# A four-layer preconditioned image stack on one core: the inverse transform by kx moved beside the transform by ky in TensorE's order

## The chip, the cores and the metric

One NeuronCore of a Trainium2 chip runs the whole program. The metric is device time in microseconds (us), the median of three executions. The kernel has TensorE (PE; its weight loads are listed apart as PEld), VectorE (DVE), ScalarE (ACT), GpSimd (POOL), and SyncE (SP), which issues every DMA. Each of these engines runs its own program in order; they meet only at semaphores.

## What is computed

The input is a batch of four images of 128 channels and 256 x 256 pixels. Four layers follow, each of the form x + layer(groupnorm(x)): a Fourier layer on 32 x 32 modes with a channel mix, a Fourier layer on 64 x 33 modes with four heads, a two-dimensional convolution by state-space kernels, and linear attention.

```python
x = x + _L0_conv_ref(_gn(x), L0_conv_weight, L0_conv_fc_w, L0_conv_fc_b)
x = x + _L1_conv_ref(_gn(x), L1_conv_weight_real, L1_conv_weight_imag, L1_conv_bias)
x = x + _L2_conv_ref(_gn(x), L2_conv_D, L2_conv_A_re0, ...)
x = x + _L3_conv_ref(_gn(x), L3_conv_q_w, L3_conv_q_b, ...)
```

The part that matters here: layers 0 and 1 are both worked out in the modes, so what they add to x is known as a small set of Fourier modes per image and channel. The third layer is a convolution along the rows and one along the columns with a kernel of its own for each channel; both are written as products with Toeplitz matrices.

## The kernel before

The program runs in stages, one after the other: the state-space kernels, the forward transform of x, the two layers in the modes, the convolution stage (`toeplitz_layer`, line 1149), the small matrices of the attention, and the attention itself (`attend`, line 1691).

The convolution stage goes over the 128 channels, two channels (`SETS`) in a turn, and over the four images of each: `NIMG` = 8 images a turn, 64 turns, 512 images in all. An image here is one channel of one batch element. For each image:

- `modes_by_kx` (lines 1295 to 1311), for two images at once, so on even k alone: 12 matmuls (L1308) that take the modes of a pair of images back along kx. Each fills 32 columns of the array (128x32 weights) and one of four groups of 32 partitions of a PSUM bank. ACT (`keep_rows`, L1375) and DVE (`low_of_rows`, L1415) take the result out as a float16 number and its rest, `rows`.
- `modes_by_ky` (lines 1313 to 1334), again for a pair, on even k: 12 matmuls on `rows` (L1328) and four on a constant term (L1332), each on 64 rows of the array, give the field of both images. DVE adds the field to x (`add_field`, L1431) and so makes `v`.
- POOL scales `v` (`norm`, L1265 into `v_norm`), ACT rounds it to float16 (`split_v`, L1386), POOL takes the rest (`low_of_v`, L1280 into `u`). POOL also makes `v_skip` (`skip`, L1265).
- `along_h` (lines 1336 to 1348): 12 matmuls of 128x128 (L1345) of `u` with the Toeplitz matrix. ACT (`keep_mid`, L1393) and DVE (`low_of_mid`, L1438) take the result out as `mid`.
- `along_w` (lines 1350 to 1360): 12 matmuls of 128x128 (L1357) of `mid` with the other Toeplitz matrix. DVE (`add_up`, L1449) adds it to `v_skip` and sums it, ACT sums its squares (`square`, L1401). After the fourth image of a channel, DVE moves the sums to their place (`x_sums`, L1456), which waits for that square.

The order on each engine is written by hand: `side_by_side` (line 142) runs a list of steps in every period k, each with a lead; a step with lead 3 works in period k on image k + 3. The steps of a period are issued in the order of the list. On PE the list is line 1362. A step for pairs does nothing in the periods where its image has an odd number. So an even period is kx, h, w and an odd one h, ky, w in the order before. POOL's list is low_of_v (2), skip (1), norm (3); ACT's keep_rows (4), keep_mid (1), split_v (3), square (0); DVE's add_field (3), low_of_rows (4), low_of_mid (1), add_up (0).

The modes of a channel for the next turn are loaded by SP (`load_modes`, L1207) after the kx matmuls have used the buffer; `modes_by_kx` waits for them at the first image of a channel (line 1301). It also waits until its PSUM buffer, one of two, has been taken out two pairs ago (line 1303). `modes_by_ky` waits for `rows` of its pair and for `v` of the pair before (lines 1320 and 1322).

Of the kernel before, what the change touches and what calls it, by code (L numbers as in the profile page):

```python
# [125 lines left out]
def start(eng, *sems):  # L126
    for s in sems:
        eng.sem_inc(s, AHEAD)


def done(n):

    return n + (1 + AHEAD)


def reusable(n, buffers):

    assert buffers <= AHEAD
    return n + (1 + AHEAD - buffers)


def side_by_side(eng, turns, per_turn, steps):


    for n in range(-max(lead for lead, _ in steps), 0):
        for lead, step in steps:
            if n + lead >= 0:
                step(0, n + lead)
    with eng.Fori(0, turns - 1) as i:
        for k in range(per_turn):  # L150
            for lead, step in steps:
                step(i + (k + lead) // per_turn, (k + lead) % per_turn)
    for k in range(per_turn):
        for lead, step in steps:
            if k + lead < per_turn:
                step(turns - 1, k + lead)
# [992 lines left out]
def toeplitz_layer(nc, sem, a, x, lhs, lhs_const, kernel_parts, x3, every, sums):  # L1149
# [4 lines left out]
    with ExitStack() as ctx:  # L1154
# [8 lines left out]
        SETS, NIMG = 2, 2 * B  # L1163
        TURNS = C // SETS
# [29 lines left out]
        def matrix_rows(j, axis, part, t):  # L1194
            return toep[j][:, 2 * axis + part, P * t:P * t + H][:, ::-1]


        def image(i, k):
            return i * NIMG + k
# [90 lines left out]
        @block.tensor  # L1290
        def _(pe):
            start(pe, rows_made, field_made, first, second)
            pe.wait_ge(tables, 16)

            def modes_by_kx(i, k):

                if k % 2:
                    return
                j, b, n = k // B, k % B, image(i, k)
                if b == 0:  # L1300
                    pe.wait_ge(modes_in[j], i * 16 + 16)

                pe.wait_ge(rows_kept, reusable(n, 3))
                for f, g in PRODUCTS:
                    for m in range(2):
                        for ri in range(2):
                            at = KX * m + K0 * ri
                            last = nc.tensor.matmul(ps_r[k // 2 % 2][at:at + K0, 0, :],  # L1308
                                                    modes[j][:, b // 2, f, K0 * m:K0 * (m + 1)],
                                                    inv_x[:, g, H * ri:H * (ri + 1)], start=(f, g) == (0, 0), stop=f == 1)  # L1310
                last.then_inc(rows_made, 2)

            def modes_by_ky(i, k):

                if k % 2:
                    return
                j, b, n = k // B, k % B, image(i, k)
                if b == 0:
                    pe.wait_ge(const_in[j], i * 32 + 32)
                pe.wait_ge(rows_kept, done(n + 1))  # L1320

                pe.wait_ge(v_kept, reusable(n + 1, 2))
                for t in range(HT):
                    h = slice(P * t, P * (t + 1))
                    for f, g in PRODUCTS:
                        for m in range(2):
                            s = slice(KX * m, KX * (m + 1))
                            nc.tensor.matmul(ps_f[(k + m) % 2][:, t, :], rows[k // 2 % 2][s, f, h], inv_y[s, g, :],  # L1328
                                             start=(f, g) == (0, 0), stop=False)
                    for m in range(2):  # L1330
                        s = slice(KX * m, KX * (m + 1))
                        last = nc.tensor.matmul(ps_f[(k + m) % 2][:, t, :], const[j][s, h],  # L1332
                                                const_row[s, W * (b // 2):W * (b // 2 + 1)], start=False, stop=True)
                last.then_inc(field_made, 2)

            def along_h(i, k):
                j, n = k // B, image(i, k)
                if k % B == 0:
                    pe.wait_ge(toep_in[j], i * 16 + 16)
                pe.wait_ge(u_kept, done(n))  # L1340
                pe.wait_ge(mid_kept, reusable(n, 2))
                for m in range(WT):
                    for t in range(HT):
                        for f, g in PRODUCTS:
                            last = nc.tensor.matmul(ps_m[k % 2][:, m, :], u[k % 2][:, f, t, P * m:P * (m + 1)],  # L1345
                                                    matrix_rows(j, 0, g, t), start=t == 0 and (f, g) == (0, 0),
                                                    stop=t == HT - 1 and f == 1)
                last.then_inc(first, 1)

            def along_w(i, k):  # L1350
                j, n = k // B, image(i, k)
                pe.wait_ge(mid_kept, done(n))
                pe.wait_ge(x3_kept, reusable(n, 2))
                for m in range(HT):
                    for t in range(WT):
                        for f, g in PRODUCTS:
                            last = nc.tensor.matmul(ps_y[k % 2][:, m, :], mid[k % 2][:, f, t, P * m:P * (m + 1)],  # L1357
                                                    matrix_rows(j, 1, g, t), start=t == 0 and (f, g) == (0, 0),
                                                    stop=t == WT - 1 and f == 1)
                last.then_inc(second, 1)  # L1360

            side_by_side(pe, TURNS, NIMG, [(4, modes_by_kx), (1, along_h), (3, modes_by_ky), (0, along_w)])

        @block.scalar
        def _(sc):
# [615 lines left out]
```

## Time and profile before

| | us |
|---|---|
| median of three runs | 4712.65 |
| the three runs | 4707.71, 4712.65, 4763.94 |
| profiled execution, its own time | 4709.82 |
| span of its trace, first to last instruction | 4708.0 |
| convolution stage, starts of its first and its last group of matmuls | 1555.79 and 3322.38 |

The engines' busy time is counted from the trace. A row of the timeline is a group of like instructions that ran one after the other, with the start of the first. PE's ends are modelled, so in what follows the distance between two starts is read and not the length of a group.

### The profile page before, as it was taken

The page shows a single profiled execution, that of the slowest core. Times are in us where ns is not written, and L with a number is a line of the kernel's source. Part 1 is how long each engine was busy: PE and PEld are TensorE (multiplying, and loading weights), DVE is VectorE, ACT ScalarE, POOL GpSimd, SP SyncE. Part 2 cuts the span into 40 slices and gives each one's busy share as a digit, 9 for nine tenths or more (in the row PEclk, how much of TensorE's full clock was granted, in tenths as well). Part 3 has the DMA queues.
Part 4 walks back from the last instruction along what each step waited for, and adds up shares of the span by engine and source line. Part 5 has one row for each costly group of instructions (what it writes and reads, how often), then busy time and mean ns, then how long its engine had stood idle before and what let it go on. Part 6 is the DMA issues. An engine that isn't in the chain of part 4 may idle for free. (4 is left out here: it accounts for less than half of the span.)

```text
span 4708.0 us, 129152 instructions
## 1 busy us (share of the span) xinstructions
PE 4315.6 (92%) x42172; PEld 3095.5 (66%) x42172; DVE 3308.1 (70%) x6118; ACT 2510.3 (53%) x4886; POOL 2728.8 (58%) x2844
## 2 busy tenths in 40 slices
PE   2799999766996899999999999999789999999999
PEld 2799999646886677777777777777543333333333
DVE  7345545365774577777777777777578888888887
ACT  1212212285663466666666666666456666666665
POOL 4000000025990699999999999999345555555554
PEclk9999999888998899999999999999899999999999
DMA  0556756595661555656565655656655555555554
GB/s 5 161 159 197 211 163 194 212 398 193 223 227 51 178 185 185 187 183 192 180 193 182 188 187 183 190 182 192 195 188 231 226 215 231 232 215 223 231 224 196
DMA packets 741651, 916.51 MB, mean 195 GB/s; under 512 B 77490, under 2 KB 703667, under 8 KB 720691
## 3 DMA queue, kind: packets, MB, share of 16 engines
q1 hardware_dynamic: 741554, 915.31, 57.6%
q8 instruction: 50, 0.82, 0.1%
q14 instruction: 47, 0.38, 0.0%
HBM read 636.77 MB, written 278.40 MB: 194 GB/s over the span
## 5 line engine op out<-in xcount | busy, mean ns | idle before, releaser
L1865 POOL TENSOR_TENSOR q<-q_exp,q_relu 128x512 f32<-128x512 f32 x512 | 652.5, 1275 | 549.8 <-DVE q_exp L1880 374.7
L1345 PE MATMUL mid_ps<-toeplitz,u 128*128 128x256 f16 x6144 | 758.2, 273 | 3.1 <-issue 3.0
L1357 PE MATMUL y_ps<-toeplitz,mid 128*128 128x256 f16 x6144 | 757.1, 273 | 1.0 <-DVE mid L1438 1.0
L1345 PEld LDWEIGHTS mid_ps<-toeplitz,u 128*128 128x128 f16 x6144 | 580.5, 98 | 122.0 <-issue 44.1
L1357 PEld LDWEIGHTS y_ps<-toeplitz,mid 128*128 128x128 f16 x6144 | 580.3, 98 | 118.8 <-issue 53.6
L1280 POOL TENSOR_TENSOR u<-v_norm,u 128x512 f16<-128x512 f32 x512 | 592.9, 1158 | 40.1
L1265 POOL TENSOR_TENSOR v_norm<-v,channel_scalars 128x512 f32<-128x512 f32 x512 | 533.2, 1041 | 100.5 <-DVE v L1431 85.2
L1431 DVE SCALAR_TENSOR_TENSOR v<-field_ps,channel_scalars,xin 128x512 f32<-128x512 f32 x512 | 382.8, 748 | 235.7 <-PE field_ps L1332 197.5
L1401 ACT ACTIVATE conv_junk<-xout 128x512 f32<-128x512 f32 x512 | 322.7, 630 | 410.2 <-DVE xout L1449 410.2
L1265 POOL TENSOR_TENSOR v_skip<-v,channel_scalars 128x512 f32<-128x512 f32 x512 | 532.8, 1041 | 0.8 <-DVE xout L1449 0.8
L1782 PE MATMUL q_ps<-att_x,w_q 128*128 128x512 f32 x1024 | 510.1, 620 | 9.4 <-DMA att_x<-x 8.8
L411 PE MATMUL half_ps<-dft_x,quad 128*128 128x128 f32 x4096 | 471.0, 277 | 33.5 <-DMA quad<-in_x 32.0
L1386 ACT ACTIVATE u<-v,channel_scalars 128x512 f16<-128x512 f32 x512 | 368.7, 720 | 239.4 <-DVE v L1431 234.8
L1835 ACT ACTIVATE q_exp<-q_ps,layer_biases 128x512 f32<-128x512 f32 x512 | 350.0, 684 | 272.3 <-POOL q L1865 186.3
L1880 DVE TENSOR_SCALAR q_exp<-q_exp 128x512 f32<-128x512 f32 x512 | 362.7, 708 | 182.2 <-ACT q_exp L1835 182.2
L411 PEld LDWEIGHTS half_ps<-dft_x,quad 128*128 128x128 f32 x4096 | 463.6, 192 | 39.8 <-issue 38.7
L1807 PE MATMUL out_ps<-qz,w_out 128*128 128x512 f32 x1024 | 481.7, 593 | 2.3 <-DVE qz L1886 1.7
L559 POOL MEMSET packed<- 128x1024 f32 x2 | 1.8, 952 | 806.6 <-POOLq L473 806.6
L435 ACT ACTIVATE half<-half_ps 128x512 f32 x256 | 152.9, 597 | 543.1 <-PE half_ps L411 543.1
L1891 DVE SCALAR_TENSOR_TENSOR att_x<-out_ps,layer_biases,att_x 128x512 f32<-128x512 f32 x512 | 379.2, 741 | 43.6 <-PE out_ps L1807 43.4
L449 DVE CUSTOM_DVE_ANT_0 square_junk<-quad 128x1024 f32<-128x1024 f32 x256 | 309.9, 1225 | 135.0 <-DMA quad<-in_x 111.3
L1782 PEld LDWEIGHTS q_ps<-att_x,w_q 128*128 128x128 f32 x1024 | 173.8, 190 | 333.9 <-issue 303.9
(274 smaller groups left out, 7798.8 us busy)
## 6 DMA issues: line engine op xcount, KB each, us to landing
quad<-in_x SPq DMA_DIRECT2D x512, 256.0 KB, 3.8
xin<-in_x SPq DMA_DIRECT2D x512, 256.0 KB, 3.3
x<-xout SPq DMA_DIRECT2D x512, 256.0 KB, 3.5
att_x<-x SPq DMA_DIRECT2D x64, 2048.0 KB, 11.7
out<-att_x SPq DMA_DIRECT2D x64, 2048.0 KB, 7.3
w_row<-in_w SPq DMA_DIRECT2D x32, 2048.0 KB, 10.5
toeplitz<-kernel_parts SPq DMA_DIRECT2D x128, 384.0 KB, 3.9
sample_rows<-x SPq DMA_DIRECT2D x32, 1024.0 KB, 5.5
```

The costliest lines, as they stand in the source:

```text
L411: last = nc.tensor.matmul(ps1[j][:, c, :], quads[j][:, t, c, :], dft_x[:, t, :], start=t == 0, stop=t == HT - 1)
L1265: return nc.gpsimd.tensor_tensor(out[:].rearrange("p t w -> p (t w)"), v[k % 4][:].rearrange("p t w -> p (t w)"), by, ALU.mult)
L1280: nc.gpsimd.tensor_tensor(u[k % 2][:, 1], v_norm[k % 2][:], u[k % 2][:, 0], ALU.subtract).then_inc(u_kept, 1)
L1345: last = nc.tensor.matmul(ps_m[k % 2][:, m, :], u[k % 2][:, f, t, P * m:P * (m + 1)], matrix_rows(j, 0, g, t), start=t == 0 and (f, g) == ...
L1357: last = nc.tensor.matmul(ps_y[k % 2][:, m, :], mid[k % 2][:, f, t, P * m:P * (m + 1)], matrix_rows(j, 1, g, t), start=t == 0 and (f, g) = ...
L1386: nc.scalar.activation(u[k % 2][:, 0], v[k % 4][:], ACT.Copy, scale=scale).then_inc(u_high, 1)
L1431: nc.vector.scalar_tensor_tensor(out=v[k % 4][:], in0=ps_f[k % 2][:], scalar=scalars[j][:, UNDO + b:UNDO + b + 1], in1=xin[j][:, b], op0=A ...
L1782: nc.tensor.matmul(ps_q[k % 2][:], w_q[:, b, :], x_of(g, k), start=True, stop=True)\
L1807: nc.tensor.matmul(ps_o[k % 2][:], w_out[:, g[0], :], qz[k][:], start=True, stop=True).then_inc(out_made, 1)
L1865: nc.gpsimd.tensor_tensor(q[PER * (g[2] % 4) + k][:], e[k][:], r[k][:], ALU.add).then_inc(q_kept, 1)
L1880: nc.vector.tensor_scalar(e[k][:], e[k][:], 1.0, None, ALU.min).then_inc(clipped, 1)
L1891: nc.vector.scalar_tensor_tensor(out=x, in0=ps_o[k % 2][:], scalar=biases[:, 1, b:b + 1], in1=x, op0=ALU.add, op1=ALU.add).then_inc(out_ke ...
```

## The change

One line of PE's program in the convolution stage. The list of steps before has kx first, with a lead of 4; after, it stands second, behind `along_h`, with a lead of 5.

```diff
-            side_by_side(pe, TURNS, NIMG, [(4, modes_by_kx), (1, along_h), (3, modes_by_ky), (0, along_w)])
+            side_by_side(pe, TURNS, NIMG, [(1, along_h), (5, modes_by_kx), (3, modes_by_ky), (0, along_w)])
```

With the lead of 5 the pair with image k + 5 falls on odd k. So an even period is now h, w, and an odd one h, kx, ky, w. The lists of the other engines stay, and so do all instructions and waits.

## Rows read from the trace of the kernel before

**Rows 1.** The page, head and part 1: busy us (share of the span), instructions

```profile
span 4708.0 us, 129152 instructions
...
PE 4315.6 (92%) x42172; PEld 3095.5 (66%) x42172; DVE 3308.1 (70%) x6118; ACT 2510.3 (53%) x4886; POOL 2728.8 (58%) x2844
```

**Rows 2.** Busy us of the engines in 200 us of the convolution stage

```profile
core 0: us, PE busy (x) PEld busy (x) DVE busy (x) ACT busy (x) POOL busy (x), PEclk, DMA share, GB/s
1700.00:1900.00 200.00, 200.00 (x2212) 158.87 (x2211) 150.22 (x290) 125.86 (x265) 185.32 (x176) 1.00 0.59 183
```

**Rows 3.** Groups by line, 1600 to 3300: busy us, mean ns | idle

```profile
L1357 PE MATMUL y_ps<-toeplitz,mid 128*128 128x256 f16 x5940 | 732.0, 273 | 0.0
L1345 PE MATMUL mid_ps<-toeplitz,u 128*128 128x256 f16 x5928 | 730.3, 273 | 0.0
```

**Rows 4.** Timeline of PE, one pair: start us, us, engine, line

```profile
2506.92 0.50 PE L1328 MATMUL field_ps<-inverse_parts,rows 64*128 64x256 f16 x6
...
2507.69 0.27 PE L1332 MATMUL field_ps<-inverse_parts,channel_const 64*128 64x256 f16 x2
2507.89 1.48 PE L1357 MATMUL y_ps<-toeplitz,mid 128*128 128x256 f16 x12
2509.31 0.51 PE L1308 MATMUL rows_ps<-inverse_parts,channel_modes 128*32 128x256 f16 x12
2509.75 1.48 PE L1345 MATMUL mid_ps<-toeplitz,u 128*128 128x256 f16 x12
2511.07 1.47 PE L1357 MATMUL y_ps<-toeplitz,mid 128*128 128x256 f16 x12
2512.38 1.47 PE L1345 MATMUL mid_ps<-toeplitz,u 128*128 128x256 f16 x12
2513.79 0.50 PE L1328 MATMUL field_ps<-inverse_parts,rows 64*128 64x256 f16 x6
```

**Rows 5.** Tile rows_ps: ns min/median/max, first and last start

```profile
L1308 PE MATMUL rows_ps<-inverse_parts,channel_modes x3072: 272/273/421, 1555.8 to 3306.9; 128*32 128x256 f16 x192
```

**Rows 6.** Timeline of PE at the stage's start

```profile
1567.25 0.27 PE L1332 MATMUL field_ps<-inverse_parts,channel_const 64*128 64x256 f16 x2
1567.45 0.51 PE L1308 MATMUL rows_ps<-inverse_parts,channel_modes 128*32 128x256 f16 x12
1567.90 0.83 PE L1345 MATMUL mid_ps<-toeplitz,u 128*128 128x256 f16 x6
```

**Rows 7.** Timeline of all engines behind a channel's last image

```profile
2514.77 1.48 PE L1357 MATMUL y_ps<-toeplitz,mid 128*128 128x256 f16 x12
...
2516.29 0.75 DVE L1449 SCALAR_TENSOR_TENSOR xout<-y_ps,channel_scalars,v_skip 128x512 f32<-128x512 f32 x1
...
2516.83 1.16 POOL L1280 TENSOR_TENSOR u<-v_norm,u 128x512 f16<-128x512 f32 x1
...
2518.01 1.01 DVE L1456 TENSOR_SCALAR x_sums<-conv_acc 128x8 f32 x1 [0.96 <-ACT conv_junk L1401]
...
2518.92 0.74 DVE L1431 SCALAR_TENSOR_TENSOR v<-field_ps,channel_scalars,xin 128x512 f32<-128x512 f32 x1
...
2519.26 1.47 PE L1345 MATMUL mid_ps<-toeplitz,u 128*128 128x256 f16 x12
2519.59 0.41 DVE L1415 SCALAR_TENSOR_TENSOR rows<-rows_ps,rows 128x256 f16<-128x256 f32 x1
2519.63 0.49 SPq L1207 DMA_DIRECT2D channel_modes<-mode_columns_all  x1
...
2519.74 1.04 POOL L1265 TENSOR_TENSOR v_norm<-v,channel_scalars 128x512 f32<-128x512 f32 x1 [0.76 <-DVE v L1431]
...
2524.12 1.16 POOL L1280 TENSOR_TENSOR u<-v_norm,u 128x512 f16<-128x512 f32 x1
...
2526.13 1.47 PE L1345 MATMUL mid_ps<-toeplitz,u 128*128 128x256 f16 x12
```

**Rows 8.** Instructions on the tile channel_modes, 1600 to 3300 us

```profile
DMA to landing us min/median/max: 2.8/3.3/4.0
```

## The prediction

> **What bounds the kernel now.** The page comes first: PE is busy for 92% of a span of 4708.0 us, and no other engine comes near it [rows 1]. That share is a mean over stages, so the second view is the busy time in stretches of the convolution stage alone: in 200 us PE is busy for all 200.00, POOL for 185.32, DVE and ACT for much less, and the granted clock is 1.00, the upper of its two levels, 2.4 GHz [rows 2]. The groups by line say the same from the other side: before both kinds of Toeplitz matmuls PE stood idle for 0.0 us over 1700 us [rows 3]. So PE sets the pace here, and POOL is next. A busy PE can still lose time inside, because the ends of its groups are modelled; the starts are not. The third view is therefore the timeline of PE over one pair of images, read by its starts [rows 4]. From ky to ky it takes 2513.79 - 2506.92 = 6.87 us. The reader should set equal groups side by side: twelve 128x128 matmuls last 1.31 us from start to start where another 128x128 group follows (2511.07 to 2512.38; h before w 1.32), but 1.42 where kx follows (2507.89 to 2509.31) and 1.41 where ky follows (2512.38 to 2513.79). The same work, 0.10 to 0.11 us longer each time that the shape in the array changes.
>
> The way back costs as much. Twelve matmuls of 128 columns' stream take 1.31 us, so 0.109 each. The kx matmuls fill a quarter of the array's columns; if four run side by side, twelve take 3 x 0.109 = 0.33, and the row has 0.44 from kx to h, 0.11 more. The ky matmuls fill half of the rows; in twos, sixteen take 8 x 0.109 = 0.87, and the row has 0.97, 0.10 more [rows 4]. That gives 5.25 us of the four big groups, 0.33 and 0.87 of the small ones, and four changes of shape of 0.10 to 0.11: 6.87, as measured. The four changes are w to kx, kx to h, h to ky, ky to w.
>
> **The change part by part.**
>
> *The order on PE.* With the lead of 5 the pair reads h, kx, ky, w, h, w. The changes of shape are h to kx, kx to ky, ky to w: three. From start to start: h before kx 1.41, kx 0.44, ky 0.97, w 1.31, h 1.32, w 1.31, in sum 6.76 against 6.87. One change of shape goes, 0.10 to 0.11 us a pair. The kx line has 3072 matmuls, 12 a pair, so 256 pairs [rows 5]; the first two run in the start of the stage where nothing stands before them, which leaves 254. 254 x 0.105 = 27 us (25 to 28).
>
> *The change that the steady state does not show* is kx to ky, from a quarter of the columns to half of the rows. The other direction occurs once at the upper clock, at the start of the stage: the last two ky matmuls start at 1567.25, kx at 1567.45, 0.20 later [rows 6]. In the steady state the same two stand at 2507.69 and the 128x128 group follows at 2507.89, also 0.20 [rows 4]. So a change between the two small shapes cost what a change to the full one does, and I take 0.44 for kx before ky. Bounds: if it cost nothing, a pair would save a second 0.105 and the kernel 54 us; if it cost double, the gain is nil.
>
> The Trainium skill says the same in TensorEngine Tiling, section Key Properties: changing the tiling mode, and not merely the tile, drains the engine. By it kx and ky are two modes, three drains stay, and the gain is one drain a pair; the row just read, 0.20 in both cases, agrees with it. Read as one mode "tiled", it would make the 54 us above.
>
> *kx is issued a period earlier.* Its own waits must already be met. Its PSUM buffer was emptied two pairs before (L1415 works once a pair). Its modes are loaded by L1207, which sits in SP's queue behind the store of the channel; in the timeline it issues at 2519.63, 4.86 us after the last image's w group at 2514.77 [rows 7]. In the new order the kx group that needs it stands behind w, h, w, h, kx, ky, w, h, w, h: 12.1 us after the start of that w, so 7.2 us after the issue. The load lands in 2.8 to 4.0 us [rows 8]. So nothing waits, at a margin of over 3 us. If it did wait, ky and w of the same period stand behind it on PE. SP itself is let go earlier by kx, but it is held by later work (w and the store), so its loads keep their places. ACT and DVE take kx's result out at the places in their lists where they did; the result is there sooner, so they wait less. I put that at nothing, since neither is the bound [rows 2].
>
> *ky comes later behind its h, and nearer to the h that needs it.* This is where the cover shrinks. From ky to the h group of its first image there stood ky, w, kx, h, w = 5.47 us (2513.79 to 2519.26); now ky, w, h, w = 4.91. The chain in that gap, field added, normed, rest taken, ends with L1280 at 2516.83 + 1.16 = 2517.99, 4.20 after ky [rows 4, 7]. Margin 0.7, from 1.3.
>
> The tighter one begins at the last w of a channel. Behind it follow add_up 2516.29, the square on ACT, x_sums 2518.01, v 2518.92, norm 2519.74, three more POOL instructions and a norm, and the rest L1280 from 2524.12 to 2525.28: 10.51 us after w started at 2514.77. The h group that needs it starts at 2526.13, 11.36 after [rows 7]. In the new order that distance holds one kx and one change of shape less: 1.31 + 1.32 + 1.31 + 1.41 + 0.44 + 0.97 + 1.31 + 1.32 + 1.31 = 10.70. Margin 0.19, from 0.85. It is positive, so I charge nothing; whatever the chain is longer than that is paid 128 times, once per channel. `rows` for the ky in between is done at 2519.59 + 0.41 = 2520.00, 5.23 after that w; ky then starts 5.79 after it. This holds too.
>
> *POOL.* Six instructions a pair; its busy 185.32 of 200 becomes 185.32 x 6.87 / 6.76 = 188.3 of 200 [rows 2]. Not yet the bound.
>
> *Ends of the stage.* The prologue has one more period and puts a kx group ahead of ky twice, at most two times 0.83 us at the lower clock; the last turn holds no kx that moves. I charge nothing. All other stages begin after this one and keep their times.
>
> **Sum.** 4709.8 us of the profiled execution less 27 is 4683. The median shown, 4712.65, lies 2.8 above that execution and would give 4685.6. I say 4684.
>
> **Rivals.**
>
> *A. The change between kx and ky is free.* For it: neither shape uses the full array. Against it: the 0.20 at the start of the stage [rows 6]. Time: 4709.8 - 54 = 4656. Chance 0.06.
>
> *B. The change does nothing.* kx to ky costs 0.2 us more than kx to h did, for example because the first weight loads of ky start later behind kx than those of h do. Against it: in the other direction no such thing shows [rows 6]. Time: 4710. Chance 0.09.
>
> *C. The tight chain takes the gain back, or more than it* (the other side). The place is the wait of h on the rest L1280 of the first image of a channel. The margin is 0.19 us. If the chain comes out 0.3 us longer than 10.51, the stage pays 0.11 x 128 = 14 us and the kernel lands at 4697; the gain is gone where it is 0.40 longer (0.21 x 128 = 27), and from there on the kernel is slower, 4722 at 0.5. For it: the chain runs through DVE, ACT, DVE and POOL, all of them in order, and POOL has only 6% to spare. Against it: each step of the chain keeps its place in its list, and what it waits for on PE comes no later than before. Chance of a visible part taken back (4690 to 4705) 0.09, of slower than before 0.04.
>
> **How the numbers follow.** The forecast holds 0.72, its own range 4678 to 4690. A has 0.06, B 0.09, C 0.09 and 0.04. The range 4666 to 4706 takes in the forecast and the partial form of C and leaves out A, B and a slower C, 0.19 together. A measurement of this kernel can tell about 2% from no change, so faster than 4618 or slower than 4807 would be needed. No case reaches either; only a surprise does: faster 0.01, same 0.97, slower 0.02.
>
> **What would show each step.** In the timeline of PE after: ky to ky 6.76 to 6.77 us; kx to ky 0.44; w to h 1.31 everywhere; no 1.42 before kx behind w. 0.34 from kx to ky would be A, 0.55 or more B. In the waits: no wait of h (L1345) on L1280 beyond a few us in total; C would show there, 128 times, and the pair behind a channel's end would be longer than the other. The granted clock stays at 1.00 and POOL's share in the stage is 94%. I am wrong if ky to ky is not 6.76 us, or if it is and the kernel's time does not follow, since then another stage has changed.

## The result: the stage came out as worked out, the time did not

The changed kernel has a median of 4711.15 us in 20 runs, from 4685.30 to 4738.54. The kernel before, now with 20 runs, has 4737.66, from 4707.71 to 4766.01. The ratio is 0.9944, with a 95% interval of 0.9918 to 0.9970: 26.5 us less, 0.56%. Forecast were 27 us less, but as 4684 in a range of 4666 to 4706, and 4711 lies outside. Both halves have to be explained: why the saving is right and why the time is wrong.

The runs of either kernel lie on steps, some 26 us apart:

| step | before, 20 runs | after, 20 runs |
|---|---|---|
| lowest | 9 runs, 4707.71 to 4716.46 | 7 runs, 4685.30 to 4691.61 |
| one up | 7 runs, 4736.77 to 4743.41 | 11 runs, 4706.57 to 4715.24 |
| two up | 4 runs, 4760.21 to 4766.01 | 2 runs, 4737.89 and 4738.54 |

The medians of the lowest steps are 4713.73 and 4687.90, 25.8 apart. In these runs either kernel happens to sit 0.75 steps up in the mean, so the medians can be compared. The profiled execution of before was on its lowest step (4709.82), that of after is one up (4711.07).

The page of the kernel before ends its second part with the granted clock of PE in 40 equal slices of the span, in tenths (9 stands for 90% or more):

```profile
PEclk9999999888998899999999999999899999999999
```

The head of the page after, to be held against [rows 1], and the same line:

```profile
span 4709.3 us, 129341 instructions
...
PE 4318.0 (92%) x42172; PEld 3140.9 (67%) x42172; DVE 3313.1 (70%) x6118; ACT 2495.0 (53%) x4886; POOL 2723.5 (58%) x2844
...
PEclk9997999877998899999999999999899999999999
```

A 7 stands in the fourth slice, 353 to 471 us, where before had a 9. (The 7s further on, for 8s, lie behind the forward transform, and nothing is lost there, as is shown below.) The span is as long as before, 4709.3 against 4708.0, though the convolution stage is shorter. The first and last ky matmul (line 1328) give the stage; here the answers for the tile `field_ps`, before first and then after (ns min/median/max, first and last start in us):

```profile
L1328 PE MATMUL field_ps<-inverse_parts,rows x3072: 269/269/417, 1557.7 to 3311.8; 64*128 64x256 f16 x192
```

```profile
L1328 PE MATMUL field_ps<-inverse_parts,rows x3072: 269/269/418, 1585.0 to 3312.8; 64*128 64x256 f16 x192
```

1754.1 us became 1727.8, so 26.3 less in the stage. But the stage begins at 1585.0 and not at 1557.7: 27.3 us were lost ahead of it, where nothing was changed.

PE's timeline after, one pair, which answers to [rows 4] (start us, us, engine, line):

```profile
2506.90 0.51 PE L1308 MATMUL rows_ps<-inverse_parts,channel_modes 128*32 128x256 f16 x12
2507.35 0.50 PE L1328 MATMUL field_ps<-inverse_parts,rows 64*128 64x256 f16 x6
...
2508.12 0.27 PE L1332 MATMUL field_ps<-inverse_parts,channel_const 64*128 64x256 f16 x2
2508.33 1.48 PE L1357 MATMUL y_ps<-toeplitz,mid 128*128 128x256 f16 x12
2509.65 1.47 PE L1345 MATMUL mid_ps<-toeplitz,u 128*128 128x256 f16 x12
2510.96 1.47 PE L1357 MATMUL y_ps<-toeplitz,mid 128*128 128x256 f16 x12
2512.27 1.47 PE L1345 MATMUL mid_ps<-toeplitz,u 128*128 128x256 f16 x12
2513.67 0.51 PE L1308 MATMUL rows_ps<-inverse_parts,channel_modes 128*32 128x256 f16 x12
2514.11 0.50 PE L1328 MATMUL field_ps<-inverse_parts,rows 64*128 64x256 f16 x6
```

From kx to kx it is 6.77 us against 6.87. The reader should look for the lines where 1.41 and 1.42 stood before: w to h is 1.31 and h to w 1.31, only h to kx is 1.40. From kx to ky it is 0.45 and 0.44, and from the last ky matmuls (2508.12) to w 0.21. Each of these was a term of the sum.

The 27.3 us ahead of the stage are lost in the forward transform. Here are the same 55 us, first before, then after with the stretch that follows (us, busy us and instructions of PE, PEld, DVE, ACT and POOL, then PEclk, DMA share, GB/s):

```profile
418.00:473.00 55.00, 55.00 (x489) 54.72 (x489) 26.80 (x51) 8.96 (x15) 0.00 (x0) 1.00 0.45 132
```

```profile
418.00:473.00 55.00, 55.00 (x262) 55.00 (x261) 10.38 (x23) 0.51 (x1) 0.00 (x0) 0.50 0.02 7
473.00:520.00 47.00, 46.48 (x407) 45.88 (x407) 30.33 (x55) 15.02 (x26) 0.00 (x0) 1.00 0.95 273
```

After, PE is granted 0.50, that is 1.2 GHz of its 2.4, for the whole of that stretch; it is busy for all 55.00 us and gets 262 matmuls done where before it got 489. By the record of the granted clock the fall lasts from 418.5 to 473.1 us, 54.6 us; half of that, 27.3, is the most that it can cost. PE's timeline after shows where it begins:

```profile
393.52 21.74 PE L411 MATMUL half_ps<-dft_x,quad 128*128 128x128 f32 x192 [0.26 <-DMA quad<-in_x]
416.13 9.19 PE L421 MATMUL spec_ps<-dft_y,half 128*128 128x66 f32 x52 [0.86 <-ACT half L435]
```

At 416.13 the ky matmuls of the forward transform start (line 421, 128x66), after PE had waited 0.86 us for ACT to take out the last `half`. 2.4 us later the clock falls. There are eight such groups in the forward transform. In the profile of before none of them fell, in that of after one did. At the start of this group the two profiles are 0.3 us apart (415.83 and 416.13), at its end 24.2 (444.46 and 468.64), at the start of the eighth group 27.2 (858.59 and 885.81). At the first kx of the convolution stage it is 27.3 (1555.79 and 1583.09). So the loss is made in the forward transform, 23.9 us of it in the group itself and the rest behind it.

The runs without a profile agree. For each run of after the mean granted clock is known: it is 0.971 to 0.973 on the lowest step, 0.965 to 0.968 one up and 0.960 two up. 54.6 us at half the clock take 0.006 off the mean of 4710 us, which is one step.

### The profile page after: what moved, and what is told of

Same layout as the page of the kernel before. It is cut to its first block and busy times, and to the rows that moved or that the text cites. A ratio compares the mean times of both kernels' runs of the same rounds, so it can differ in the third digit from the quotient of the medians.

```text
span 4709.3 us, 129341 instructions
## 1 busy us (share of the span) xinstructions
PE 4318.0 (92%) x42172; PEld 3140.9 (67%) x42172; DVE 3313.1 (70%) x6118; ACT 2495.0 (53%) x4886; POOL 2723.5 (58%) x2844
## 5 line engine op out<-in xcount | busy, mean ns | idle before, releaser
L1345 PEld LDWEIGHTS mid_ps<-toeplitz,u 128*128 128x128 f16 x6144 | 598.6, 98 | 77.9 <-issue 4.2
```

## The experiments

The eleven runs were made in three lots, each on one chip and beside the kernel before. Two theories were open: that the saving is one change of shape in the array per pair, and that the steps belong to the eight groups of line 421 and not to the change. In every profile the mean clock between 240 and 885 us tells how many of the groups fell, since one fall lowers it by 0.04; the part of the eighth group that lies behind 885 us kept the upper clock in all of them.

### The changed kernel once more

No edit.

> The changed kernel itself, again, beside the kernel before on the same chip. Theory 1 (one change of shape a pair is saved, and apart from that the time of either kernel has steps of some 26 us, one for each group of ky matmuls of the forward transform, line 421, in which the granted clock falls to half): the runs of both kernels lie on steps 26 us apart, before at 4711, 4738, 4764, after at 4685, 4711, 4738; ratio of the medians anywhere from 0.989 to 1.000, about 0.9944 in the mean. Rival (the fall of the clock in the forward transform belongs to the changed kernel): before stays on its lowest step, 4708 to 4716, and after lies one step above 4685 in most runs.

Measured: 4707.50 us, ten runs on three steps (4680.60 to 4685.06, 4705.06 to 4712.19, 4738.51); before 4757.62 in 18 runs, on steps too (4709.11; 4731 to 4736; 4753 to 4763; 4781 and 4785). In this lot before sat 1.7 steps up in the mean and after 0.7, so the medians are 50 us apart and the ratio was 0.9899 (0.9862 to 0.9936), far from 0.9944. The steps belong to both kernels, and the rival that laid them on the change falls. A ratio of the two depends on which steps the runs fall on; that the first lot gave nearly the forecast 27 us is partly luck.

### Filling the gap ahead of line 421, in the kernel after and before

```diff
+                    pe.wait_ge(half_kept, done(quad_of(b, wt, 0, QUADS - 4)))
+                    for c in range(4):
+                        for t in range(HT):
+                            nc.tensor.matmul(ps1[0][:, c, :], dft_x[:, t, :], dft_x[:, t, :], start=t == 0, stop=t == HT - 1)
                     pe.wait_ge(half_kept, done(quad_of(b, wt, 0, QUADS - 1)))
                     for g in range(kgroups):
```

In the kernel after:

> The changed kernel with eight extra matmuls of line 411's shape, on a constant table, into a PSUM bank that is free, in the 1.14 us between the last matmul of line 411 and the first of line 421, in all eight places; their result is not used. Theory 1 with the gap as the cause of the fall: no stretch at half clock between 240 and 885 us, every run on the lowest step, 4683 to 4693, and the spread of the runs under 10 us. Rival (the ky matmuls of line 421 themselves let the clock fall, gap or no gap): steps of 26 us remain, median near 4711. Cost of the extra matmuls themselves at most 8 x 0.1 us.

In the kernel before:

> The kernel before with the same eight extra matmuls at the same eight places. Theory 1: every run on the lowest step of the kernel before, 4708 to 4718, 26 to 27 us above the changed kernel with the same filling, whatever the steps do to the two without it. Rival (the change is worth something else than one change of shape, and part of 0.9944 was luck with the steps): the two filled kernels differ by less than 20 us or by more than 33.

Measured: after 4686.39 us (4683.46 to 4688.32, six runs), before 4713.07 (4711.34 to 4717.80, nine runs). No run of either is a step up. This is the change without the steps: 26.7 us, where 27 was forecast. The stretch of the eight groups in the filled kernel after, then for comparison in the kernel after as it was, and with the gap made longer (a later section); columns as above:

```profile
240.00:885.00 645.00, 644.20 (x5697) 639.30 (x5696) 336.47 (x629) 133.84 (x224) 0.00 (x0) 1.00 0.62 180
```

```profile
240.00:885.00 645.00, 636.54 (x5376) 630.29 (x5376) 331.20 (x616) 133.22 (x223) 0.00 (x0) 0.96 0.62 180
```

```profile
240.00:885.00 645.00, 631.74 (x5111) 626.75 (x5112) 310.20 (x579) 167.20 (x260) 0.00 (x0) 0.92 0.58 168
```

One expectation was off: the filling was to cost under 0.1 us a gap. Its lines (PE's timeline, filled kernel after):

```profile
415.47 1.95 PE L418 MATMUL half_ps<-dft_x 128*128 128x128 f32 x16
417.26 2.90 PE L425 MATMUL spec_ps<-dft_y,half 128*128 128x66 f32 x25
```

The eight matmuls stand as 16 records and last 1.79 us to the start of line 425, the former line 421. They overrun the gap of 1.14 us: line 425 starts 1.90 us after the last matmul of line 411, so 0.76 us later, eight times, 6 us in all.

### kx early, but ahead of h

```diff
-[(1, along_h), (5, modes_by_kx), (3, modes_by_ky), (0, along_w)]
+[(5, modes_by_kx), (1, along_h), (3, modes_by_ky), (0, along_w)]
```

> The changed kernel with kx again ahead of h, but with the lead of 5, so that the odd period is kx, h, ky, w: kx is issued a period early as in the change, and there are four changes of shape a pair as before. Theory 1: ky to ky 6.87 us, convolution stage 26 us longer than with the change, that is from its first to its last ky 1753 against 1727. Rival (the gain is that kx is issued earlier, not the order beside ky): 6.77 and 1727.

Measured: 4738.11 us in one run, with the clock fallen in one group (one step of some 26 us less is 4712, the lowest step of before). First and last ky:

```profile
L1328 PE MATMUL field_ps<-inverse_parts,rows x3072: 269/269/417, 1586.0 to 3339.7; 64*128 64x256 f16 x192
```

1753.7 us, like before. PE's timeline:

```profile
2506.05 0.51 PE L1308 MATMUL rows_ps<-inverse_parts,channel_modes 128*32 128x256 f16 x12
2506.50 1.48 PE L1345 MATMUL mid_ps<-toeplitz,u 128*128 128x256 f16 x12
2507.91 0.50 PE L1328 MATMUL field_ps<-inverse_parts,rows 64*128 64x256 f16 x6
...
2508.89 1.49 PE L1357 MATMUL y_ps<-toeplitz,mid 128*128 128x256 f16 x12
2510.22 1.47 PE L1345 MATMUL mid_ps<-toeplitz,u 128*128 128x256 f16 x12
2511.53 1.47 PE L1357 MATMUL y_ps<-toeplitz,mid 128*128 128x256 f16 x12
2512.93 0.51 PE L1308 MATMUL rows_ps<-inverse_parts,channel_modes 128*32 128x256 f16 x12
```

kx to kx is 6.88 us. w before kx takes 1.40 and h before ky 1.41, so both prices are back; the early kx alone is worth nothing. The rival that laid the gain on it falls.

### ky ahead of kx

```diff
-[(1, along_h), (5, modes_by_kx), (3, modes_by_ky), (0, along_w)]
+[(1, along_h), (3, modes_by_ky), (5, modes_by_kx), (0, along_w)]
```

> The changed kernel with ky ahead of kx in the odd period: h, ky, kx, w. Three changes of shape as in the change, with the one between the two small shapes the other way round. Theory 1: 6.77 us from ky to ky, 0.97 from ky to kx, stage 1727. If the change from ky to kx cost more or less than the one from kx to ky: 6.77 plus or minus that.

Measured: 4711.34 us in one run, one group fallen; from its first to its last ky 1727.2 us, as expected. PE's timeline:

```profile
2500.47 0.51 PE L1308 MATMUL rows_ps<-inverse_parts,channel_modes 128*32 128x256 f16 x12
...
2506.26 0.50 PE L1328 MATMUL field_ps<-inverse_parts,rows 64*128 64x256 f16 x6
...
2507.03 0.27 PE L1332 MATMUL field_ps<-inverse_parts,channel_const 64*128 64x256 f16 x2
2507.23 0.51 PE L1308 MATMUL rows_ps<-inverse_parts,channel_modes 128*32 128x256 f16 x12
2507.68 1.48 PE L1357 MATMUL y_ps<-toeplitz,mid 128*128 128x256 f16 x12
2509.00 1.25 PE L1345 MATMUL mid_ps<-toeplitz,u 128*128 128x256 f16 x10
```

kx to kx 6.76; ky to kx 0.97, kx to w 0.45. The change of shape between the two small groups costs the same in either direction, and as much as one to the full array. The Trainium skill's sentence in TensorEngine Tiling (Array Packing), section Key Properties, that changing the tiling mode drains the engine, agrees with all of these rows; they put the price of a change at 0.10 to 0.11 us.

### A longer chain behind the last w of a channel

```diff
                     ve.wait_ge(squared, done(n))
+                    nc.vector.tensor_scalar(delay[:], every[:, 0], 1.0, None, ALU.mult)
                     nc.vector.tensor_scalar(sums[:, :, :, bass.ds(i * SETS + j, 1)]...
```

> The changed kernel with one extra DVE instruction (a copy of 128x512, about 0.65 to 0.71 us) ahead of x_sums, once per channel; its result is not used. Rival C's mechanism: the chain from the last w of a channel to the h that needs it becomes 11.0 to 11.2 us against a distance of 10.71 on PE, so PE waits 0.3 to 0.6 us at one h per channel, 128 times: stage from first to last ky 1727 + 40 to 75. If the margin of 0.2 to 0.4 us is not what holds h, or DVE's idle time takes the instruction in: 1727.

Measured: 4763.93 us in one run, one group fallen. First and last ky, and PE from the last w of a channel to the h that needs its `u`:

```profile
L1329 PE MATMUL field_ps<-inverse_parts,rows x3072: 269/269/418, 1586.3 to 3363.0; 64*128 64x256 f16 x192
```

```profile
2500.21 1.49 PE L1358 MATMUL y_ps<-toeplitz,mid 128*128 128x256 f16 x12
...
2509.64 1.47 PE L1358 MATMUL y_ps<-toeplitz,mid 128*128 128x256 f16 x12
2511.38 1.48 PE L1346 MATMUL mid_ps<-toeplitz,u 128*128 128x256 f16 x12 [0.27 <-POOL u L1281]
```

The stage takes 1776.7 us, 48.9 more than with the change alone, inside the 40 to 75 expected. From the channel's last w to that h it is 11.17 us in place of 10.71, and the w ahead of the h takes 1.74 us in place of 1.31. At the other places it takes 1.60 to 1.62 or 1.74 to 1.75; over the stage there are 127 such places, and they add 46 of the 48.9 us. With the change alone nobody waited for `u`. So rival C's chain is real, and its price is what was said, once per channel and from the margin on; the margin was enough.

### A longer gap ahead of line 421

```diff
+                            if j == NX - 1:
+                                nc.scalar.activation(late[:], dft_x[:, 0, :].unsqueeze(1).broadcast_to([P, 6, 2 * KX]),
+                                                     ACT.Copy).then_inc(lated, 1)
+                                sc.wait_ge(lated, (b * WT + wt) * turns + i + 1)
```

> The changed kernel with one extra ACT instruction (128x768, some 0.9 us) ahead of every fourth taking-out of the forward transform, so that the wait between lines 411 and 421 gets longer, about 2 us between their starts in place of 1.14; its result is not used. If the gap is what lets the clock fall: the clock falls in most of the eight groups of line 421, each then 24 us longer, in all 100 us and more. If the ky matmuls themselves do it: one or none of eight, as before.

Measured: 4739.97 us in one run. The gap from the last matmul of the one line to the first of the other was 2.01 us in place of 1.14, and the clock fell in two groups of eight, not in most; 4739.97 less two steps of some 26 us is 4688, the lowest step. Neither of the two expectations came, most or at most one. In the profiles with the gap as it was, the clock fell in 5 of 48 groups; with the gap filled in 0 of 48. The times say it more strongly: of the 30 runs of the kernel after 19 were a step up or more, and of 60 of the kernel before 46, but none of the 37 runs of the kernels with a filling. Two of eight agrees with a gap that makes the fall likelier, but it is too few to show it, and a longer gap doesn't make it sure.

### Two kx groups together, and a filling that fits

The count of changes of shape can be carried on: with the kx matmuls of two pairs one behind the other in every second odd period, two pairs have five changes in place of six.

```diff
-            def modes_by_kx(i, k):
...
+            def kx_pair(i, k):
...
+            def modes_by_kx(i, k):
+
+                if k == 0 and isinstance(i, int) and i == 0:
+                    kx_pair(i, k)
+                if k % 4 != 2:
+                    return
+                kx_pair(i, k)
+                if not (isinstance(i, int) and i == TURNS - 1 and k + 2 == NIMG):
+                    kx_pair(i + (k + 2) // NIMG, (k + 2) % NIMG)
...
-                    sp.wait_ge(rows_made, done(last))
-                    load_modes(i + 1, j)
...
                     load_x(i + 1, j)
+                    if j == 0:
+                        sp.wait_ge(rows_made, done(image(i, NIMG - 1)))
+                        load_modes(i + 1, 1)
+                    elif more:
+                        sp.wait_ge(rows_made, done(image(i + 1, B - 1)))
+                        load_modes(i + 2, 0)
```

`kx_pair` is the former `modes_by_kx`. The modes are now loaded ahead of the store in SP's queue, since the second pair needs them earlier.

> The filled changed kernel with the kx matmuls of two pairs one behind the other in every second odd period (the second pair of one channel and the first of the next), and none in the other odd period; the modes of a channel are loaded a good period earlier for it. Two pairs then have five changes of shape in place of six. Theory 1 (each change of shape costs 0.10 to 0.11 us wherever it stands): 13.43 us for two pairs against 13.54, 128 x 0.105 = 13 us, so 4673 where the filled changed kernel has 4686. Rival (what the change saved was particular to kx beside ky, and a second kx group behind the first saves nothing): 4686. Rival C of the prediction (chains of the other engines take over): above 4680, with PE waiting in the stage.

> The filled changed kernel again, on the same chip as the one with two kx groups together. Theory 1: 4683 to 4690 in every run, no step of 26 us.

Measured, on the same chip: 4678.54 us (4676.31 to 4679.28) against 4687.70 (4686.52 to 4690.41), so 9.2 less and not 13; 4673 was not reached. Then both with `range(2)` in place of `range(4)` in the filling, four matmuls:

> The kernel with two kx groups together, with four extra matmuls in each of the eight gaps in place of eight. With eight, line 421 started 1.90 us after the last matmul of line 411, against 1.14 with none: 8 x 0.76 = 6 us spent. With four they end within the gap: 1.14 again, and 6 us less, 4672 to 4673. If four suffice to hold the clock, no step of 26 us in any run; if they do not, some run lies 26 us higher.

> The changed kernel with four extra matmuls in each gap. By the same count 6 us under the 4686 to 4688 of eight: 4680 to 4682 in every run. The distance to the kernel with two kx groups together 9 to 14 us.

Measured, again on one chip: 4672.28 us (4670.31 to 4678.59, six runs) and 4682.93 (4680.36 to 4685.10, six runs), 10.7 apart. Four matmuls fit into the gap, and no run of either is a step up. PE's timeline of the kernel with two kx groups:

```profile
2505.94 0.50 PE L1350 MATMUL field_ps<-inverse_parts,rows 64*128 64x256 f16 x6
...
2510.86 1.47 PE L1367 MATMUL mid_ps<-toeplitz,u 128*128 128x256 f16 x12
2512.27 0.84 PE L1320 MATMUL rows_ps<-inverse_parts,channel_modes 128*32 128x256 f16 x24
2513.04 0.50 PE L1350 MATMUL field_ps<-inverse_parts,rows 64*128 64x256 f16 x6
...
2517.96 1.47 PE L1367 MATMUL mid_ps<-toeplitz,u 128*128 128x256 f16 x12
2519.36 0.50 PE L1350 MATMUL field_ps<-inverse_parts,rows 64*128 64x256 f16 x6
```

And the same at the start of the stage:

```profile
1557.73 0.83 PE L1320 MATMUL rows_ps<-inverse_parts,channel_modes 128*32 128x256 f16 x12 [3.99 <-DMA channel_modes<-mode_columns_all]
```

Two kx groups last 0.77 us to ky, 0.32 more than one. ky to ky over two pairs is 13.42 us, where 13.43 was expected; 128 times 0.12 under 13.54 makes 15 us. What the expectation left out is at the start: the third kx group now stands ahead of the first ky and waits 3.99 us for the modes of the second channel, which were not needed there before. 15 less 4 is 11, against the 10.7 measured. In the profile on the other chip the same wait was 5.42 us, and 15 less 5.4 is 9.6, against the 9.2 measured there. 4672.28 is the best of all; the kernel before had 4734.61 in the same lot, the ratio is 0.9869 (0.9829 to 0.9909).

## Why the prediction was right in the change and wrong in the time

**The order on PE**: right, in every distance of the sum. 6.77 us for 6.76; h to kx 1.40 for 1.41, kx to ky 0.44 for 0.44, w to h 1.31.

**kx to ky**: the value taken from the one place in the start of the stage held. Rivals A (free) and B (double) fall by the 0.44, and the reversed order shows it a second time.

**kx a period earlier**: nothing waited for modes. The longest row of kx among the waits after, 1650 to 3270 us, is

```profile
PEld rows_ps L1308 <- issue: 37.7, 179, 0.2
```

0.2 us each time, what the weight loads stand still at every change of shape. A second row, of 60 times, names L1415 (DVE, `rows`); it too is 0.2 us each time, and no h before kx was longer than 1.40, so this is no further wait. kx early alone changed nothing in the kernel with kx ahead of h.

**The tight chain**: its margin was put at 0.19 us. The same places after, the w, x_sums, the rest `u` and the h that needs it:

```profile
2501.56 1.48 PE L1357 MATMUL y_ps<-toeplitz,mid 128*128 128x256 f16 x12
...
2504.80 1.04 DVE L1456 TENSOR_SCALAR x_sums<-conv_acc 128x8 f32 x1 [0.96 <-ACT conv_junk L1401]
...
2510.93 1.16 POOL L1280 TENSOR_TENSOR u<-v_norm,u 128x512 f16<-128x512 f32 x1
...
2512.27 1.47 PE L1345 MATMUL mid_ps<-toeplitz,u 128*128 128x256 f16 x12
```

`u` ends at 2510.93 + 1.16 = 2512.09, 10.53 us after w; h starts at 2512.27, 10.71 after. The margin is 0.18. At the other channel of a turn it is 0.39. Rival C did not come; its price per us was then measured with the longer chain.

**POOL**: 188.3 of 200 was worked out, 187.44 measured:

```profile
1700.00:1900.00 200.00, 200.00 (x2255) 163.11 (x2254) 154.09 (x296) 125.62 (x267) 187.44 (x179) 1.00 0.61 188
```

**The ends of the stage** were charged at nothing and cost something. 256 pairs at 0.107 us (6.873 less 6.766 in the mean) would be 27.4; from its first to its last ky the stage gave 26.3. From the first kx to the first w it was 13.43 us before (1555.79 to 1569.22) and 14.04 after (1583.09 to 1597.13). The range of 25 to 28 for the saving holds all the same.

**The sum**: this is where the prediction failed, in the base and not in the 27. The step that failed is "All other stages begin after this one and keep their times". Neither half is so: the forward transform runs ahead of the convolution stage, and it doesn't keep its time. A fall of the clock in one of its eight groups costs 24 to 27 us, and in the 20 runs of either kernel 0.75 of them fell in the mean. The falls that were profiled stand in the second, third, fourth, sixth and seventh group, so no single group is at fault. The sum started from 4709.8, the profiled execution of before, in which none had fallen, and granted 2.8 us to its difference from the median; for falls it had no term. The range carried the unknowns of the changed stage alone and left out one that was as large as the saving itself. The sign of it stood in the table of times: three runs of one program at 4707.71, 4712.65 and 4763.94, the last two steps above the others, and it was left out of account. Said with the runs in hand, a range that takes in one step, 4680 to 4740, would have held, and with 0.75 falls a run the middle is near 4703. That the range missed is not bad luck of one profile: 13 of the 20 runs lie above 4706. The prediction's last sign of being wrong did name this case: the distance on PE comes out and the time does not follow, "since then another stage has changed".

**A reading**: the working speaks of "matmuls of 128 columns' stream". The rows show 128x128 weights with 256 columns streamed [rows 4]; the 0.109 us a matmul is a measured distance and stands.

**The chances** were given to the saving: 0.97 for within 2%, and the saving is 0.56%.

What stays open: why one group falls and its neighbour with the same gap does not. The runs show that the falls stop when the gap is filled and that the lost time is that of the clock. They do not show what decides a single case, nor why the kernel before sat 0.75, 1.7, 1.3 and 1.1 steps up in its four sets of runs, with the same program; whether the change moves that rate is open as well.

## What to carry to other kernels

Read starts, not ends, on a PE that looks full, and set equal groups side by side: a group that is longer where its neighbour has another shape in the array shows the price of the change, here 0.10 to 0.11 us, and putting the small shapes together saves one price each time. Before a time is forecast from one profile, look whether the runs shown lie on steps; if they do, find the stage that makes them, because a step can be worth as much as the change. A gap on PE that is short and looks harmless can be filled with matmuls of no use, if they end before what PE waits for: four of them took the steps of some 26 us away, and the gap stayed at 1.14 us.

## What the runs showed of the hardware

The clock did not come back while line 421 ran. In the stretch shown above PE was busy for 55.00 of 55 us at 0.50, and the clock rose only at 473.1, 4.5 us after the 128x128 matmuls of line 411 had begun again:

```profile
468.64 6.61 PE L411 MATMUL half_ps<-dft_x,quad 128*128 128x128 f32 x38
```

At the full clock, the same matmuls kept it: the other seven groups of this profile ran through their 28.6 us at 1.00. So the same work went with either level. In all seven falls that were profiled the clock fell 2.2 to 2.6 us after the group's first matmul and stayed down for 54.6 us. The Trainium skill, in TensorE: Matmul & The Clock Gate, section A second HAM failure mode: psum-queue depth-cycling, tells of a kernel in which frequent short idles of PE between groups of matmuls make the clock swing. Here an idle of 0.86 us stands once in some 88 us, and a fall followed it in 5 of 48 cases; the trace agrees in that a short idle can be followed by a fall, and shows no swinging.

What a change of shape costs can be seen in the weight loads. In the kernel before, the loads of a group behind a change and of one without (PEld, start us, us):

```profile
2509.75 1.21 PEld L1345 LDWEIGHTS mid_ps<-toeplitz,u 128*128 128x128 f16 x12 [0.21 <-issue]
2510.97 1.30 PEld L1357 LDWEIGHTS y_ps<-toeplitz,mid 128*128 128x128 f16 x12
```

Their matmuls start at 2509.75 and 2511.07 [rows 4]. Between two 128x128 groups the first load starts 0.11 us ahead of the first matmul, under the matmuls of the group before. At every change of shape between 1650 and 3260 us, in the profiles of before, of after, of ky ahead of kx and of the two kx groups, load and matmul start within 0.005 us of each other. The head start that is missing is as long as the price. That the one is the cause of the other is not shown; no run changes the loads alone.

A float32 matmul of 128x128 of the filling left two records in the trace: eight of them stand as 16, 0.11 us apart, and lasted 1.79 us.
